# Second convolution: products and matrices in more slots, three multiplies on GpSimd

**Profiler page.** One profiled execution on the slowest core, in us unless ns is written; L12 is line 12 of the kernel. 1 busy time (PEld: TensorE's weight loads), 2 busy tenths in 40 slices (PEclk: granted clock), 3 DMA queues, 4 the chain that ended last, 5 costly groups with the idle time before them and its releaser, 6 DMA issues.

```text
span 493.3 us, 7780 instructions
## 1 busy us (share of the span) xinstructions
PE 467.3 (95%) x1993; PEld 341.2 (69%) x1996; DVE 333.1 (68%) x500; ACT 228.4 (46%) x497; POOL 267.8 (54%) x300
## 2 busy tenths in 40 slices
PE   5999999989998889799999999999999999999995
PEld 2644454445557777468888888777788888888883
DVE  3678983332223599567999986766777677777763
ACT  3700006423332767565555556455555555555551
POOL 4497412670004999925656567734666556565650
PEclk9899999999999999899999999999999999999999
DMA  7299310222213563124555553534555655555431
GB/s 236 72 358 369 99 43 3 74 64 86 85 64 85 148 167 84 43 72 151 161 161 159 160 160 111 162 102 139 180 184 159 182 165 162 162 156 164 162 124 43
DMA packets 51858, 67.33 MB, mean 136 GB/s; under 512 B 6938, under 2 KB 32442, under 8 KB 51836
## 3 DMA queue, kind: packets, MB, share of 16 engines
q1 hardware_dynamic: 42864, 54.94, 37.3%
q10 hardware_dynamic: 8204, 10.03, 6.0%
q0 software_dynamic: 768, 2.10, 1.4%
HBM read 60.72 MB, written 6.32 MB: 136 GB/s over the span
## 4 chain that ended last, share of the span: by engine, by line
PE 79%; issue 6%; DMA 6%; DVE 4%; POOL 3%; ACT 2%; SPq 0%; DVEq 0%; POOLq 0%; ACTq 0%
PE PS L1673 16%; PE PS L1674 16%; PE PS L1675 16%; PE PS L1557 6%; PE PS L1575 3%; PE PS L1445 2%; PE PS L1447 2%; PE PS L1446 2%; PE PS L1633 2%; PE PS L1363 2%; DMA CN<-ctx 2%; PE PS L1401 2%; DMA TW<-kp 2%; POOL xsort L551 1%; PE PS L1635 1%
## 5 line engine op out<-in xcount | busy, mean ns | idle before, releaser
L605 POOL TENSOR_TENSOR WL<-WR,WH 128x256 fp32r<-128x256 f32 (+1 forms) x128 | 153.6, 1221 | 118.0 <-ACT WH L809 118.0
L1673 PE MATMUL PS<-XH,WH 128*128 128x512 f32 x256 | 101.2, 395 | 1.7 <-POOL WL L605 1.5
L1675 PE MATMUL PS<-XH,WL 128*128 128x512 f32 x256 | 99.7, 389 | 0.0
L1674 PE MATMUL PS<-XL,WH 128*128 128x512 f32 x256 | 99.7, 389 | 0.0
L1256 DVE TENSOR_TENSOR TK<-SI,WB 128x512 f32<-128x512 f32 x62 | 81.6, 1316 | 6.5
L867 ACT ACTIVATE HI<-TK 128x512 fp32r<-128x512 f32 x64 | 40.5, 633 | 88.6 <-DVE TK L1256 87.7
L809 ACT ACTIVATE WH<-WR 128x256 fp32r<-128x256 f32 (+1 forms) x128 | 64.9, 520 | 14.6 <-PE PS L1675 14.5
L1260 DVE TENSOR_TENSOR LO<-TK,HI 128x512 fp32r<-128x512 f32 x64 | 45.1, 705 | 32.2 <-ACT HI L867 32.2
L1250 DVE TENSOR_TENSOR SI<-SI,PS 128x512 f32<-128x512 f32 x64 | 43.6, 681 | 20.4 <-ACT SI L860 20.3
L1673 PEld LDWEIGHTS PS<-XH,WH 128*128 128x128 f32 x256 | 48.1, 188 | 13.2 <-POOL WL L605 2.6
L1675 PEld LDWEIGHTS PS<-XH,WL 128*128 128x128 f32 x256 | 48.1, 188 | 10.1
(11 more groups left out here) (180 smaller groups left out, 714.9 us busy)
## 6 DMA issues: line engine op xcount, KB each, us to landing
WR<-w SPq DMA_DIRECT2D x64, 256.0 KB, 2.7
WB<-wtok SPq DMA_DIRECT2D x124, 128.0 KB, 2.8
WR<-w SPq DMA_DIRECT2D x64, 128.0 KB, 2.4
GU<-gu ACTq DMA_DIRECT2D x8, 512.0 KB, 7.0
TW<-kp1d SPq DMA_DIRECT2D x32, 128.0 KB, 3.0
TW<-kp SPq DMA_DIRECT2D x16, 128.0 KB, 6.0
DN<-dn ACTq DMA_DIRECT2D x8, 256.0 KB, 7.4
xsort<-zero ACTq DMA_DIRECT2D x1, 1920.0 KB, 9.5
```

Source lines behind the costliest of these rows:

```text
L605: pool.tensor_tensor(WL[:, u, w], WR[:, u, w], WH[:, u, w].bitcast(F32), ALU.subtract).then_inc(s_wl[part], 1)
L1673: pe.matmul(dst, high, xh, start=start, stop=False)
L1674: pe.matmul(dst, high, xl, start=False, stop=False)
L1675: return pe.matmul(dst, low, xh, start=False, stop=stop)
```

**Starting point.**

| what | value |
|---|---|
| median of three runs | 496.4 us |
| profiled execution | 495.17 us, span 493.3 us |
| PE busy | 467.3 us (95%) |
| VectorE (DVE) busy | 333.1 us (68%) |
| GpSimd (POOL) busy | 267.8 us (54%) |
| ScalarE (ACT) busy | 228.4 us (46%) |
| matmuls of the second convolution | start between 156.2 and 197.3 us |
| GpSimd between its tenth product and the first gather | idle 45.40 us |

**Reference program.**

```python
kv = einsum('bhil,bhjl->bijhl', k_, v_)       # k = v = ctx: 16 heads of 8 channels, so kv is symmetric in i, j
y = irfft(rfft(kv, 2L) * rfft(ssm_kernel, 2L))[..., :L]   # causal convolution along l, one filter per head
out = y + kv * D
out = einsum('bijhl,bhil->bjhl', out, q_)     # q = layernorm(x): multiply by the query, sum over i
x = x + tanh(g_xattn[1]) * out
x = x + tanh(g_ffn[1]) * L1_ffn(layernorm(x)) # router over 64 experts, top 8, all experts computed densely, and a shared one
```

**Modification.**

- The products of steps 0 to 4 go to XN and those of 5 to 9 to OT; the ring KVH takes the rest, so 20 products can be made before the first matmul.
- The ring of matrices has 12 slots: 4 in TW and 8 in CRT, which has been turned into halves by then. They are loaded two at a time (256 KB), and the first 12 are asked for after the first convolution. The first four loads of expert weights follow them at once instead of after step 19.
- GpSimd multiplies the heads 3, 7 and 11 of the first half by the query. It waits for VectorE's first sum before that and before product 20.
- Two gathers no longer have a product between them. ScalarE and TensorE turn the quarters of the query at other steps. VectorE's first sum waits for the tenth convolution, since it writes into OT.

```diff
@@ -40,6 +40,10 @@
 HALVES = 2
 ROWS = LT * B // HALVES
 KVS = 10
+SPARE = 5
+MADE = 2 * SPARE + KVS
+SHARED_HEADS = (3, 7, 11)
+TWS = 12
 HALF = HEAD // 2
 
 SYM = HALF * HEAD + HALF * HALF
@@ -125,6 +129,21 @@
         KV = sb("KV", [P, GROUP, LT * B * PAIRS])
 
         KVH = KV[:, :, :].rearrange("p u n -> p (u n)")[:, 0:KVS * ROWS * SYM].rearrange("p (g n) -> p g n", g=KVS)
+        def product_slot(g):
+
+
+            if g < 2 * SPARE:
+                t = XN if g < SPARE else OT
+                t = t[:, :, :].rearrange("p a c -> p (a c)")
+                return t[:, ROWS * SYM * (g % SPARE):ROWS * SYM * (g % SPARE + 1)]
+            return KVH[:, g % KVS, :]
+
+        def toeplitz_slot(g):
+
+            u = g % TWS
+            return TW[:, u:u + 1, :] if u < 4 else CRT[:, 2 * (u - 4):2 * (u - 4) + 2, :].rearrange(
+                "p a c -> p (a c)").unsqueeze(1)
+
         CR = KV[:, GROUP - 2:GROUP, :].rearrange("p u n -> p (u n)").rearrange("p (b t m) -> p b t m", b=B, t=LT)
         K = sb("K", [P, K_COLS])
         lessb = sb("lessb", [P, P], BF16)
@@ -219,7 +238,8 @@
         s_in = {n: sem("in_" + n) for n in ("x0", "x1", "ctx0", "ctx1", "cst", "small", "kp1", "kp1d", "rw", "sh0", "zero", "rw1", "ws1", "wtok0",
                                            "wtok1", "wbs0", "wbs1", "out")}
         s_w0 = [sem(f"in_w0_{e}") for e in range(2)]
-        s_T = [[sem(f"in_toeplitz{a}_{u}") for u in range(4)] for a in range(2)]
+        s_T = [[sem(f"in_toeplitz_{u}") for u in range(4)]]
+        s_T.append(s_T[0] + [sem(f"in_toeplitz1_{u}") for u in range(4, TWS // 2)])
         s_crth = sem("ctx_by_halves")
         s_y1 = sem("conv1_out_of_psum")
         s_const = sem("constants_made")
@@ -243,6 +263,7 @@
         s_kv = [sem(f"kv{a}") for a in range(2)]
         s_conv = [sem(f"conv{a}") for a in range(2)]
         s_z = [sem(f"times_query{a}") for a in range(2)]
+        s_zp = sem("times_query1_by_gpsimd")
         s_red = [sem(f"summed{a}") for a in range(2)]
         s_back = [sem(f"back_in_psum{a}") for a in range(2)]
         s_res = [sem(f"residual{a}") for a in range(2)]
@@ -378,10 +399,28 @@
                     toeplitz(0, kp0, GROUP * i + u, u)
 
             sp.wait_ge(s_in["kp1d"], 16)
-            for u in range(4):
-
-                sp.wait_ge(s_conv[0], H)
-                toeplitz(1, kp1d, u, u)
+            sp.wait_ge(s_conv[0], H)
+            sp.wait_ge(s_crth, 1)
+
+            def toeplitz1(g):
+
+                rows = bass.AP(tensor=kp1d.tensor, offset=0, ap=[[KP, H], [1, P], [1, L]])
+                u = g % TWS
+                t = TW[:, u:u + 2, :] if u < 4 else CRT[:, 2 * (u - 4):2 * (u - 4) + 4, :].rearrange(
+                    "p (o t) c -> p o (t c)", o=2)
+                sp.dma_start(t, rows[g % H:g % H + 2, :, :].rearrange("o p l -> p o l")
+                             ).then_inc(s_T[1][u // 2], 16)
+
+            def raw(part, g, u, n):
+                w = WPARTS[part]
+                sp.dma_start(WR[:, u:u + 1, w], w1[bass.ds(g - NP1 * n, 1), :, w].rearrange("o p n -> p o n")
+                             ).then_inc(s_raw[part][u], 16)
+
+            for g in range(0, TWS, 2):
+                toeplitz1(g)
+            for u in range(2):
+                for part in range(2):
+                    raw(part, u, u, 0)
             if True:
 
                 sp.wait_ge(s_scat, 16 * B)
@@ -417,13 +456,8 @@
 
             def toeplitz_again(g):
 
-                sp.wait_ge(s_conv[1], g - 3)
-                toeplitz(1, kp1d, g % H, g % 4)
-
-            def raw(part, g, u, n):
-                w = WPARTS[part]
-                sp.dma_start(WR[:, u:u + 1, w], w1[bass.ds(g - NP1 * n, 1), :, w].rearrange("o p n -> p o n")
-                             ).then_inc(s_raw[part][u], 16)
+                sp.wait_ge(s_conv[1], g + 2 - TWS)
+                toeplitz1(g)
 
             def raw_again(part, g, u, n):
 
@@ -457,12 +491,7 @@
                 sp.wait_ge(s_end, q + 1)
                 sp.dma_start(out_n[:, 2 * q:2 * q + 2, :], X[:, 2 * q:2 * q + 2, :]).then_inc(s_in["out"], 16)
 
-            for g in range(4, H + 4):
-                toeplitz_again(g)
-            for u in range(2):
-                for part in range(2):
-                    raw(part, u, u, 0)
-            for g in range(H + 4, 2 * H):
+            for g in range(TWS, 2 * H, 2):
                 toeplitz_again(g)
             for u in range(2):
                 raw_again(0, 2 + u, u, 0)
@@ -553,10 +582,10 @@
 
             def product1(g):
                 n = g // H
-                if g >= KVS:
+                if g >= MADE:
 
                     pool.wait_ge(s_conv[1], g + 1 - KVS)
-                y, c = KVH[:, g % KVS, :], half_head(CRTH, n, g % H)
+                y, c = product_slot(g), half_head(CRTH, n, g % H)
                 pool.tensor_tensor(lower(y).rearrange("p a (j i) -> p a j i", i=HEAD),
                                    c.unsqueeze(2).broadcast_to([P, ROWS, HALF, HEAD]),
                                    c[:, :, 0:HALF].unsqueeze(3).broadcast_to([P, ROWS, HALF, HEAD]), ALU.mult
@@ -568,7 +597,7 @@
 
             pool.wait_ge(s_conv[0], H)
             pool.wait_ge(s_crth, 1)
-            for g in range(KVS):
+            for g in range(MADE):
                 product1(g)
             pool.wait_ge(s_byo[0], 16 * ((BLOCKS + 1) // 2))
             pool.wait_ge(s_byo[1], 16 * (BLOCKS // 2))
@@ -586,12 +615,20 @@
             gather(5)
             rstd_of(2, (1,))
             for b in range(6, B):
-                product1(KVS + b - 6)
                 gather(b)
-            for g in range(KVS + 2, H):
-                product1(g)
             rstd_of(2, (2,))
-            for g in range(H, 2 * H):
+
+            def times_query1(g):
+
+                pool.wait_ge(s_y1, 3 * g + 3)
+                pool.wait_ge(s_tv[2], 2)
+                pool.tensor_tensor(pairs(Y1[:, g, :]), pairs(Y1[:, g, :]), over_j(half_head(VT, 0, g), ROWS),
+                                   ALU.mult).then_inc(s_zp, 1)
+
+            pool.wait_ge(s_red[1], 1)
+            for g in range(MADE, 2 * H):
+                if (g - MADE) % 3 == 0 and g < MADE + 9:
+                    times_query1(SHARED_HEADS[(g - MADE) // 3])
                 product1(g)
             rstd_of(3, range(2))
 
@@ -881,18 +918,16 @@
             normed_quarter(2, forward, 0)
             conv_out(5)
             turned_one(2, 0, 0)
-            for g in range(6, 8):
-                conv_out(g)
             normed_quarter(2, forward, 1)
-            conv_out(8)
+            conv_out(6)
             turned_one(2, 1, 1)
-            for g in range(9, 18):
+            for g in range(7, 14):
                 conv_out(g)
             normed_quarter(2, forward, 2)
-            for g in range(18, 20):
+            for g in range(14, 16):
                 conv_out(g)
             turned_one(2, 2, 0)
-            for g in range(20, H + 8):
+            for g in range(16, H + 8):
                 conv_out(g)
             act.wait_ge(s_in["ws1"], 16)
             act.activation(WSH[:, :], WS[:, :], ACT.Copy).then_inc(s_wsh, 1)
@@ -1183,12 +1218,21 @@
 
             def times_query1(g):
 
+                if g in SHARED_HEADS:
+                    return
                 dve.wait_ge(s_y1, 3 * g + 3)
                 dve.tensor_tensor(pairs(Y1[:, g % H, :]), pairs(Y1[:, g % H, :]),
                                   over_j(half_head(VT, g // H, g % H), ROWS), ALU.mult).then_inc(s_z[1], 1)
 
             def sums1(g):
-                dve.wait_ge(s_z[1], g + 1)
+
+                if g in SHARED_HEADS:
+                    dve.wait_ge(s_zp, SHARED_HEADS.index(g) + 1)
+                else:
+                    dve.wait_ge(s_z[1], g + 1 - sum(h < g for h in SHARED_HEADS))
+                if g == 0:
+
+                    dve.wait_ge(s_conv[1], 2 * SPARE)
                 dve.tensor_reduce(half_head(OT, g // H, g % H), pairs(Y1[:, g % H, :]), AX.X, ALU.add
                                   ).then_inc(s_red[1], 1)
 
@@ -1622,14 +1666,15 @@
 
             def convolve1(g):
                 y = CBANK[g % 4]
-                pe.wait_ge(s_T[1][g % 4], 16 * (g // 4 + 1))
+                pe.wait_ge(s_T[1][g % TWS // 2], 16 * (g // TWS + 1) + (16 * H // GROUP if g % TWS < 8 else 0))
                 pe.wait_ge(s_kv[1], 2 * g + 2)
                 if g >= 4:
 
                     pe.wait_ge(s_y1, 3 * (g - 3))
-                near, far = TW[:, g % 4, 0:P], TW[:, g % 4, P:2 * P]
+                t, kv = toeplitz_slot(g), product_slot(g)
+                near, far = t[:, 0, 0:P], t[:, 0, P:2 * P]
                 n = 4 * SYM
-                early, late = KVH[:, g % KVS, 0:n], KVH[:, g % KVS, n:2 * n]
+                early, late = kv[:, 0:n], kv[:, n:2 * n]
                 pe.matmul(PS[:, y, 0:n], near, early, start=True, stop=True)
                 pe.matmul(PS[:, y, n:2 * n], near, late, start=True, stop=False)
```

(8 more changed lines are left out.)

**After the run.** Change in run time: -1.5%.

The changed kernel takes 488.05 us, the median of four runs from 487.62 to 490.21 us; the kernel before takes 496.56 us in four runs (493.81 to 497.18). The ratio is 0.9848 with a 95% interval of 0.98 to 0.9895, so 5.2 to 9.9 us are gained. Run again beside the experiments, the kernel before took 494.91 us (19 runs); against that number the gain would be 6.9 us, so the 8.5 us between the two medians are in part the chance of four runs. The profiled executions differ by 6.8 us: 495.17 us (span 493.3 us) before and 488.37 us (span 486.5 us) after.

What follows compares the result with a forecast made beforehand. TensorE, VectorE and GpSimd all lie near the second convolution's end; along VectorE 2.3, 3 and 2 us make 7.3 us, the transposes gain 7 us, less 0.4 us for waits: 496.4 to 489.8 us, range 487.3 to 493.0.

Steps and rivals of the forecast that it cites:

- The serial chain behind the stage passes the gain on whole: After the transposes back, a serial chain runs to the pair loop, TensorE filling the end; the stage's gain arrives whole.
- The query is turned earlier, by about 167.2 us, which is 2.3 us: Second convolution: the query is turned by about 167.2 us, so VectorE's multiplies, begun at 169.48 us before, start 2.3 us earlier.
- The first two multiplies take 1.3 us instead of 4.36: Start of VectorE's multiplies: GpSimd is idle until the first sum, so the first two take 3 us less.
- Three multiplies given to GpSimd are worth 2 us: VectorE, 173.84 to 194.12 us: three multiplies of about 0.7 us each given away save 2 us.
- the last sum at 186.8 us: End of VectorE's sums in the second convolution: 7.3 us gained brings the last sum from 194.12 to 186.8 us.
- The 0.4 us held back for unforeseen waits: Taken off the 7 us gained at the transposes, as allowance for waits not foreseen.
- TensorE's floor is 186.7 us and both load waits go: Second convolution: 29 heads and three turns from 156.24 us end at 186.7 us; matrix-load waits of 3.2 and 2.9 vanish.
- The transposes were forecast near 187.5 us: Transposes back behind the last sum: start near 187.5 us instead of 194.5, 7 us gained.
- The way to the other side: GpSimd's three multiplies and back-to-back products hold VectorE, pair-sized loads come late: 498 us; slower by over 1%, chance 0.04.

Runs made afterwards that it cites:

- product slots alone: The kernel before with the 20 product slots and the new order of the turns, 4 matrix slots loaded singly, all multiplies on VectorE: 489.78 us, ratio 0.9891.

**Why the prediction was right, and which of its terms were not.**

**The cause.** The main cause is the ten more products that GpSimd makes while it idles in the blocks, because that takes them out of VectorE's way. In the kernel before, VectorE's first two multiplies by the query lasted 4.36 us while GpSimd ran products back to back; after the change they lasted 1.26 us. These 3.1 us are half of the gain in the stage, which runs from the add that ends the blocks to the residual add behind the transposes: 40.31 us before and 34.01 us after. Another 1.9 us are an earlier start of VectorE, and they hardly count while the products are in the way. Three runs show it. With the twenty product slots, but four matrix slots and all multiplies on VectorE, the stage was 35.03 us and the kernel took 489.78 us. With the twelve matrix slots, but ten product slots and all multiplies on VectorE, the stage was 39.67 us and the kernel took 493.56 us. Both started VectorE early. With the changed kernel left as it is, but for six of the products made just when VectorE begins, its first two multiplies lasted 6.46 us, the stage 38.85 us and the kernel 492.82 us. The page "SBUF — State Buffer" of the Trainium skill, section "Who interferes with whom", says that a VectorE instruction with two SBUF inputs contends with a GpSimd instruction that reads SBUF, while one with at most one SBUF input, outside the two-port modes, does not. By that rule the multiply (Y and VT) is held and the sum (Y alone) is not, and the traces agree: the sums last 0.67 to 0.68 us beside products and without them.

**The serial chain behind the stage passes the gain on whole.** This held: from the residual add to the end it is 298.3 us before and 298.2 us after.

**The query is turned earlier, by about 167.2 us, which is 2.3 us.** VectorE began at 167.13 us, but the blocks of that execution ended 0.47 us earlier, so it is 1.9 us: 12.87 us after the end of the blocks instead of 14.75. It does not hang on the load waits: with four matrix slots again VectorE began 12.7 to 13.2 us after the end of the blocks, and with ten product slots 12.9 us. All the runs kept the new order of the turns, in which ScalarE copies two heads fewer between the first and the second quarter of the query, so the early start is put down to that order by elimination; it was not run alone. And an early start alone is worth little: with the twelve matrix slots but only ten product slots VectorE's first two multiplies lasted 4.96 us, and the stage was only 0.64 us shorter than before.

**The first two multiplies take 1.3 us instead of 4.36.** They took 1.26 us; the 3 us stood in the sum as they came.

**Three multiplies given to GpSimd are worth 2 us.** This term was mis-sized; they are worth 0.5 to 0.9 us. With them back on VectorE the last sum ended 33.7 us after the end of the blocks instead of 33.2, and 21.2 us after VectorE's first multiply instead of 20.3. The forecast took VectorE's own multiply of about 0.7 us off three times and did not ask what GpSimd does meanwhile. The two engines take turns: a multiply beside products lasts 0.78 us on the chain and 0.60 us when GpSimd stands, and the one behind a multiply of GpSimd's, which lasts 1.27 us, takes 1.42 us. So in two of the three heads VectorE waited for nearly all that it was spared. The forecast had the last sum at 186.8 us. It came at 187.46, though the blocks of that execution ended 0.47 us earlier: 1.1 us more than the terms gave. From the end of the blocks the three terms of 2.3, 3 and 2 us came to 1.9, 3.1 and 1.2 us, the last with whatever else changed behind the first sum. The 0.4 us held back for unforeseen waits covered a part.

**TensorE's floor is 186.7 us and both load waits go.** It had head 28 done near 187 us and waited 0.5 us for the last sum, so the floor was rightly placed just under VectorE's chain. But the forecast read two pieces of 3.2 and 2.9 us for matrix loads in the chain of waits as time in which TensorE stands, and that step was wrong: in the kernel before its weight loads waited for matrices 1.2 us in all, and the rest of the pieces was the flight of loads beside its work. With four matrix slots again these waits were 3.3 us, while five such pieces of 3.1 to 3.6 us stood in its chain; the kernel took 489.47 us, and the stage was 1.22 us longer, as TensorE then finished after VectorE. The error did not reach the time, since the sum was taken along VectorE.

**The time.** The transposes were forecast near 187.5 us and began at 187.51 us. That close a hit is luck in part: 0.47 us of it is the earlier end of the blocks, which no term of the forecast stands for. In the profiled pair the kernel gained 6.8 us, 6.3 of them in the stage; in the medians 8.5 us, with an interval of 5.2 to 9.9 us by the ratio, and 6.9 us against the 19 later runs of the kernel before. The forecast gain of 6.6 us, to 489.8 us, lies inside that, and the measured 488.05 us inside the stated range of 487.3 to 493.0 us. The way to the other side, GpSimd's products and multiplies holding VectorE to 498 us, is a true mechanism, as the run with six misplaced products shows, where it took back 4.84 us of the stage, but the change puts the products where VectorE has nothing to multiply.

**What to carry to other kernels.**

When two engines wait for each other's access to memory, the moment at which the helper works counts for more than how much work it is given: look for a long stretch in which it idles (here 45 us) and make buffers, dead ones if need be, for what it can do ahead. Before moving an operation to the helper, count the time that it takes there as time in which the main engine may be held; only the difference is saved. A DMA piece in a chain of waits is the flight of a transfer, so read beside it how long the engine really stood, for TensorE at its weight loads: two pieces of 3.2 and 2.9 us were 1.2 us of waiting there.

**What the runs showed of the hardware.**

A run of GpSimd tensor operations with no gap holds a VectorE multiply for more than the one instruction in progress. In the run with six products made just when VectorE begins, one multiply of VectorE's lasted 5.66 us, through about ten of them, each 0.4 to 0.6 us long; alone it takes 0.68 us. Later in the same trace, and in all others, the two alternate: a product then takes 1.37 us instead of 0.93, and the multiply 0.78 instead of 0.60. What lets VectorE in at one time and not at the other isn't settled by these runs.

In some of the kernels TensorE spent a part of a stretch of about 5 us behind the stage at the lower of its two clock levels, 1.2 GHz instead of 2.4, and in others it did not. With the multiplies back on VectorE a step of two matmuls took 0.64 us in that stretch instead of 0.33. From the windows of the changed kernel, then of the one with four matrix slots (stretch, length and busy us, granted clock as a share of the full one, DMA share, GB/s):

```profile
190.00:195.00 5.00, 2.31 (x15) 1.00 0.00 0
195.00:200.00 5.00, 4.81 (x16) 0.66 0.19 54
```

```profile
190.00:195.00 5.00, 3.22 (x21) 1.00 0.05 11
195.00:200.00 5.00, 3.61 (x20) 1.00 0.18 54
```

From the residual add to the end of the span it is 298.2 to 299.2 us in the four profiled kernels that had such a stretch (before, after, multiplies back on VectorE, product slots alone) and 296.9 to 297.0 us in the three that had none. So such a stretch goes with 1.2 us or more, as far as seven executions tell. The kernel with six misplaced products was as idle ahead of it as the changed one (2.30 and 2.31 us busy of 5) and kept its full clock, so how idle TensorE was in those 5 us does not tell the two cases apart, and what does stays open.
